# The second attention split in two stages a period apart, and the experts' layers in one row

### What does this kernel compute?

```python
x = x + ln(first(ln(x)))
x = x + ln(second(ln(x)))

def first(x):                          # H 16, Dh 64
    q, k, v = x @ Wq, silu_conv4(x @ Wk), silu_conv4(x @ Wv)
    q, k = group_rms(q) * qnw, group_rms(k) * knw
    cum = cumsum(log_sigmoid(x @ Wf + bf), axis=1)
    s = q @ k.T / 8 + cum[:, None] - cum[None, :]        # per head, causal
    o = softmax(s) @ v
    return (o / rms(o) * onw * silu(x @ Wg)) @ Wo

def second(x):                         # 16 heads of 8
    h = rms(x, n1_w)
    q, k, v = rms(h @ wq.T), rms(h @ wk.T), h @ wv.T
    ao = softmax_causal(q @ k.T * 8 ** -0.5) @ v @ wo.T
    x = x + ao_with_first_32_channels_zero
    xf = rms(x, n2_w)
    w = top2(softmax(xf @ gate_w.T))                      # four experts
    o0 = gelu(xf @ e0_up.T) @ e0_down.T
    o1 = (silu(xf @ e1_w1.T) * (xf @ e1_w2.T)) @ e1_down.T
    o2 = gelu(gelu(gelu(xf @ e2_l1.T) @ e2_l2.T) @ e2_l3.T) @ e2_l4.T
    o3 = gelu(gelu(xf @ e3_down.T) @ e3_up.T) @ e3_out.T
    return x + sum_of(w_i * o_i)_with_first_32_channels_zero
```

### What was edited?

Block B is split. A new block C holds the output projection of the first attention, the residual and norms, and the second attention's projections, root, pads, their turning and their copies. Block B, now one sequence behind, begins with the scores; block E is two behind, so the pipeline has 36 periods where it had 35. `x1` is doubled. On TensorE the second attention's scores and values now stand among the projections of the first, the turning of the pads goes to the end of the period, after the gate logits, and the experts' layers e2a to e3b stand in one row ahead of the units of keys and queries, with e2c after the first two units. The gate projections g00 and g01 go behind `attend_a(4)`. The value unit v11 is computed a period later, in the period that uses it. On the vector engine the routing weights go to the start of the period, the pads and the first norm behind the residual sum. The scalar engine's order follows.

```diff
-WORK = ([("A", "cum"), ("A", "k00"), ("A", "k01"), ("A", "k10"), ("A", "k11"), ("B", "kpT"), ("B", "qpT")]
-        + [("A", n) for n in ("kT0", "qT0", "kT1", "qT1", "kT2", "qT2", "kT3", "qT3")]
-        + [("B", "oB0"), ("B", "oB1"), ("B", "aT"), ("E", "down0"), ("E", "down1"), ("B", "wo0"), ("B", "wo1"),
-           ("A", "g00"), ("A", "g01"), ("A", "g10"), ("A", "g11"), ("X", "xT"), ("X", "gate_logits"), ("B", "xfT"),
+WORK = ([("A", "q00"), ("A", "k00"), ("A", "cum"), ("A", "k01"), ("A", "q01"), ("A", "k10"), ("C", "qk"), ("A", "q10"),
+         ("A", "k11"), ("A", "q11")]
+        + [("A", n) for n in ("kT0", "qT0", "kT1", "qT1", "kT2", "qT2")]
+        + [("B", "oB0"), ("B", "oB1"), ("A", "kT3"), ("A", "qT3"), ("B", "aT"), ("E", "down0"), ("E", "down1"),
+           ("B", "wo0"), ("B", "wo1"),
+           ("A", "g00"), ("A", "g01"), ("A", "g10"), ("A", "g11"), ("X", "xT"), ("X", "gate_logits"), ("C", "kpT"), ("C", "qpT"),
+           ("B", "xfT"),
            ("B", "route"), ("B", "e1a"), ("B", "e1b"), ("X", "v00"), ("X", "v01")])
-SPARE = [("A", "q00"), ("E", "e2a"), ("B", "attn_out"), ("E", "e3a"), ("E", "e2b"), ("B", "hT"), ("B", "qkv0"), ("B", "qkv1"),
-         ("A", "q01"), ("A", "q10"), ("A", "q11"), ("E", "e0"), ("X", "v10"), ("X", "v11")]
+SPARE = [("C", "attn_out"), ("B", "outB0"), ("C", "hT"), ("A", "v11"), ("B", "outB1"), ("C", "vv"), ("X", "v10")]
 ATTENTION = [("B", f"B{p}") for p in range(PAIRS)] + [("A", f"A{p}") for p in range(PAIRS)]
-SCORES = [("E", "e3b"), ("E", "e2c")] + ATTENTION + [("A", "yTa"), ("A", "yTb")]
+SCORES = (ATTENTION[:PAIRS] + [("E", n) for n in ("e2a", "e3a", "e0", "e2b", "e3b", "e2c")] + ATTENTION[PAIRS:]
+          + [("A", "yTa"), ("A", "yTb")])
 TURNED = ["kT0", "qT0", "kT1", "qT1", "kT2", "qT2", "kT3", "qT3", "yTa", "yTb"]
-BLOCKS_AHEAD = {"X": 2, "A": 1, "B": 0, "E": -1}
+BLOCKS_AHEAD = {"X": 2, "A": 1, "C": 0, "B": -1, "E": -2}
...
             def square_b(seg):
-                pool.wait_ge(qk_copied.sem, seg.of(qk_copied, TT))
-                pool.wait_ge(h1_lo.sem, seg.of(h1_lo, 0))
+                pool.wait_ge(*used(seg, "qk"))
+                if "E" in seg.offset:
+                    pool.wait_ge(h1_lo.sem, seg.at("E", h1_lo, 1))
...
             def copy_outT_b(seg, half):
+                bank, slot, _ = work_of(seg, f"outB{half}")
                 act.wait_ge(*multiplied(seg, f"B{4 * half + 3}"))
-                act.activation(outT_b[:, 2 * half:2 * half + 2, :].rearrange("p g t -> p (g t)"), out_banks[half][:],
-                               ACT.Copy).then_inc(outT_b_ready.sem, 1)
+                if "C" in seg.offset:
+                    act.wait_ge(o_gated.sem, seg.at("C", o_gated, 3))
+                act.activation(outT_b[:, 2 * half:2 * half + 2, :].rearrange("p g t -> p (g t)"), bank[:], ACT.Copy)\
+                   .then_inc(work_freed[slot], 1)
 
...
-            def copy_qk(t):
-                def stage(seg):
-                    bank, slot = filled(seg, f"qkv{t}")
-                    if t == 0:
-                        act.wait_ge(k_lo.sem, seg.of(k_lo, 0))
-                        act.wait_ge(q_lo.sem, seg.of(q_lo, 0))
-                    act.activation(qk[:, t].rearrange("p a h d -> p (a h d)"), bank[:, 0:2 * D], ACT.Copy)\
-                       .then_inc(qk_copied.sem, 1)
-                return "B", stage
-            def copy_v(t):
-                def stage(seg):
-                    bank, slot, _ = work_of(seg, f"qkv{t}")
-                    act.activation(vb[:, t, :, 0:DB], bank[:, 2 * D:3 * D].rearrange("p (h d) -> p h d", d=DB),
-                                   ACT.Copy).then_inc(work_freed[slot], 1)
-                return "B", stage
+            def copy_qk(seg):
+                bank, slot = filled(seg, "qk")
+                act.wait_ge(k_lo.sem, seg.of(k_lo, 0))
+                act.wait_ge(q_lo.sem, seg.of(q_lo, 0))
+                act.activation(qk[:].rearrange("p t a h d -> p (t a h d)"), bank[:], ACT.Copy).then_inc(work_freed[slot], 1)
+
+            def copy_v(seg):
+                bank, slot = filled(seg, "vv")
+                act.activation(vb[:, :, :, 0:DB], bank[:, 0:TT * D].rearrange("p (t h d) -> p t h d", t=TT, d=DB),
+                               ACT.Copy).then_inc(work_freed[slot], 1)
...
-            run(act, project_q("q00"), gelu_of("e2a", h2a), tanh_kg_of("k00"), tanh_kg_of("k01"), gelu_of("e3a", h3a),
-                gelu_of("e2b", h2b), ("B", copy_hT), tanh_kg_of("k10"), copy_qk(0), copy_qk(1), copy_v(0), copy_v(1),
-                project_q("q01"), tanh_kg_of("k11"), project_q("q10"), project_q("q11"), gelu_of("e0", h0),
-                gelu_of("e3b", h3b), gelu_of("e2c", h2c), ("B", fetch_exp), ("B", copy_k_pads), ("B", copy_q_pads),
-                attend_b(0, 1, 2, 3, 4, 5), turn("kT", k_turned, 0), turn("qT", q_turned, 0), attend_b(6, 7),
-                turn("kT", k_turned, 1), ("B", lambda s: copy_outT_b(s, 0)),
-                turn("qT", q_turned, 1), turn("kT", k_turned, 2), turn("qT", q_turned, 2), ("B", lambda s: copy_outT_b(s, 1)),
-                turn("kT", k_turned, 3), turn("qT", q_turned, 3), attend_a(0, 1), ("B", copy_aT), attend_a(2, 3),
-                tanh_kg_of("g00"), tanh_kg_of("g01"), ("B", keep_head),
-                attend_a(4), tanh_kg_of("g10"), tanh_kg_of("g11"), attend_a(5), ("X", copy_xT), attend_a(6),
-                ("X", gate), ("B", copy_xfT), attend_a(7), ("B", tanh_e1), ("B", route), ("B", hi_e1), ("B", keep),
-                v_unit(0), v_unit(1), v_unit(2), ("A", turned_y), v_unit(3), ("B", fetch_gelu))
+            run(act, project_q("q00"), tanh_kg_of("k00"), attend_b(0, 1), tanh_kg_of("k01"), project_q("q01"), attend_b(2, 3),
+                ("C", copy_hT), tanh_kg_of("k10"), ("C", copy_qk), attend_b(4, 5), project_q("q10"),
+                ("B", lambda s: copy_outT_b(s, 0)), tanh_kg_of("k11"), project_q("q11"), attend_b(6, 7),
+                ("A", lambda s: tanh_of_v(s, 3)), ("E", fetch_gelu), gelu_of("e2a", h2a), gelu_of("e3a", h3a),
+                ("B", lambda s: copy_outT_b(s, 1)), gelu_of("e0", h0), gelu_of("e2b", h2b), ("C", copy_v), gelu_of("e3b", h3b),
+                turn("kT", k_turned, 0), turn("qT", q_turned, 0), gelu_of("e2c", h2c), ("E", fetch_exp),
+                turn("kT", k_turned, 1), turn("qT", q_turned, 1), turn("kT", k_turned, 2), turn("qT", q_turned, 2), attend_a(0),
+                turn("kT", k_turned, 3), attend_a(1), turn("qT", q_turned, 3), ("B", copy_aT), attend_a(2, 3),
+                ("B", keep_head), attend_a(4), tanh_kg_of("g00"), tanh_kg_of("g01"),
+                attend_a(5), tanh_kg_of("g10"), tanh_kg_of("g11"), ("X", copy_xT), attend_a(6),
+                ("X", gate), ("C", copy_k_pads), ("C", copy_q_pads), ("B", copy_xfT), attend_a(7), ("B", tanh_e1), ("B", route), ("B", hi_e1), ("B", keep),
+                v_unit(0), v_unit(1), v_unit(2), ("A", turned_y))
...
-                dve.wait_ge(x1_copied.sem, seg.of(x1_copied, 0))
+                x1 = x1s[seg.offset["C"] % 2]
+                if seg.offset["C"] >= 2:
+                    dve.wait_ge(x1_copied.sem, seg.at("C", x1_copied, -1))
...
-            run(dve, ("A", take_cum), gelu_lo("e2a", h2a), silu_kg("k00"), sum_qk("q", 0, 0), ("B", stats_of_o),
-                sum_qk("k", 0, 0), ("B", layernorm_o), ("B", stats_of_b), silu_kg("k01"), ("B", layernorm_b),
-                gelu_lo("e3a", h3a), ("B", split_hT), gelu_lo("e2b", h2b), silu_kg("k10"), sum_qk("k", 0, 1), ("B", root_b),
-                sum_qk("q", 0, 1), silu_kg("k11"), ("B", pads), sum_qk("k", 1, 0), sum_qk("q", 1, 0), sum_qk("q", 1, 1),
-                sum_qk("k", 1, 1), ("A", root_qk), ("A", lambda s: scale_qk(s, 0)), turn("kT", k_turned, 0),
-                turn("qT", q_turned, 0), ("A", lambda s: scale_qk(s, 1)), turn("kT", k_turned, 1), turn("qT", q_turned, 1),
-                gelu_lo("e0", h0), turn("kT", k_turned, 2), turn("qT", q_turned, 2),
-                turn("kT", k_turned, 3), turn("qT", q_turned, 3), gelu_lo("e3b", h3b), ("B", outputs_b), gelu_lo("e2c", h2c),
-                ("E", route_weights), copy(0), ("X", stats_x), copy(1), ("E", lambda s: mix(s, (0, 1, 2, 3))),
-                ("E", stats_of_out), ("B", first_norm), copy(2), ("E", finish), ("B", residual_b), ("X", layernorm_x),
-                silu_kg("g00"), silu_kg("g01"), copy(3),
-                ("B", normalize_b), silu_kg("g10"), silu_kg("g11"), copy(4), ("X", split_xT), copy(5),
-                ("X", gates), ("B", split_xfT), ("A", lambda s: sum_o(s, 0)), copy(6), ("B", route), ("B", swiglu),
-                ("A", lambda s: sum_o(s, 1)), copy(7), ("X", gates_log_first), ("A", lambda s: sum_o(s, 2)), ("A", root_o),
-                ("A", scale_o), silu_v(0), silu_v(1), silu_v(2), ("X", gates_log_rest), ("A", split_y), silu_v(3))
+            run(dve, silu_kg("k00"), ("A", take_cum), sum_qk("q", 0, 0), ("E", route_weights), ("C", stats_of_o),
```

(142 more changed lines are left out.)

33 lines of the change are left out of this document (15 added, 18 removed).

### What does the profiler show before the change?

The page is one execution under the profiler, slowest core; times in us unless marked ns, Lnnn a source line. Parts: engine busy times, 40 slices in busy tenths (PEclk is TensorE's granted clock), DMA queues, the critical chain, the costliest instruction groups (busy, mean ns, idle before and its releaser), DMA issues. The chain is left out here.

```text
span 3300.4 us, 59809 instructions
## 1 busy us (share of the span) xinstructions
PE 2754.4 (83%) x21888; PEld 1805.8 (55%) x21888; DVE 2298.5 (70%) x5922; ACT 1517.3 (46%) x2720; POOL 1209.5 (37%) x1761
## 2 busy tenths in 40 slices
PE   0788888888888888888888888888888888888875
PEld 0455556555556555556555556555556555556553
DVE  5567776767776767767767777777767667777664
ACT  0345544455544455544445544545544445544443
POOL 2333433343333343434343434333334333434331
PEclk9889988898888889989888889989989889989887
DMA  3111101111101111101111101111101111101110
GB/s 109 45 43 42 33 19 45 42 45 45 30 19 45 43 45 45 39 9 45 43 45 45 36 13 45 43 45 45 42 9 43 43 45 45 42 10 42 42 43 4
DMA packets 125114, 128.43 MB, mean 39 GB/s; under 512 B 30484, under 2 KB 111768, under 8 KB 124568
## 3 DMA queue, kind: packets, MB, share of 16 engines
q1 hardware_dynamic: 100248, 74.22, 8.1%
q0 software_dynamic: 24576, 50.38, 5.7%
HBM read 18.85 MB, written 4.98 MB: 7 GB/s over the span
## 5 line engine op out<-in xcount | busy, mean ns | idle before, releaser
L802 ACT ACTIVATE probs<-scores 128x768 f32<-128x768 f32 x512 | 410.8, 810 | 366.8 <-PE scores L1538 236.9
L763 ACT ACTIVATE tanh_a<-work 128x512 f32<-128x512 f32 x256 | 152.9, 597 | 463.9 <-PE work L1462 462.4
L1462 PE MATMUL work<-w_k,xh 128*128 128x512 f16 x1024 | 305.5, 380 | 0.0
L1536 PE MATMUL scores<-arena 128*128 128x256 f16 (+1 forms) x1024 | 260.4, 264 | 0.0
L1099 DVE SCALAR_TENSOR_TENSOR arena<-tanh_a,work 128x512 f32<-128x512 f32 x256 | 171.9, 682 | 116.3 <-ACT tanh_a L763 115.0
L1634 PE MATMUL scores<-mask,identb 128*128 128x384 bf16 x512 | 175.1, 436 | 92.6 <-ACT kTb L860 91.9
L1537 PE MATMUL scores<-q,k 70*128 70x256 f16 (+3 forms) x1024 | 249.8, 265 | 0.0
L693 POOL DMA_DIRECT2D q<-o_sb x128 | 70.0, 547 | 428.0 <-ACT o_sb L792 428.0
L1150 DVE TENSOR_TENSOR arena<-work,arena 128x512 f16<-128x512 f32 x128 | 88.2, 689 | 197.7 <-ACT arena L786 195.6
L1552 PE MATMUL pv<-vs,probs 128*128 128x65 f32 x1024 | 220.2, 300 | 0.0
L1551 PE MATMUL pv<-vs,probs 128*128 128x65 f32 x1024 | 218.8, 299 | 1.4 <-ACT probs L802 1.4
(11 more groups left out here) (327 smaller groups left out, 7235.5 us busy)
## 6 DMA issues: line engine op xcount, KB each, us to landing
arena<-arena SPq DMA_DIRECT2D x512, 64.0 KB, 2.6
arena<-o_sb POOLq DMA_DIRECT2D x512, 64.0 KB, 2.5
k<-arena SPq DMA_DIRECT2D x256, 64.0 KB, 2.6
q<-o_sb POOLq DMA_DIRECT2D x256, 64.0 KB, 2.4
x_load<-in_L_attn_x SPq DMA_DIRECT2D x32, 128.0 KB, 2.1
x_keep<-in_L_attn_x SPq DMA_DIRECT2D x32, 128.0 KB, 2.1
out<-x_keep SPq DMA_DIRECT2D x32, 128.0 KB, 1.8
arena<-in_L_attn_kconv_w SPq DMA_DIRECT2D x1, 2048.0 KB
```

What stands on the lines that cost most here:

```text
L763: act.activation(tanh_a[:, n % 2, :], bank[:], ACT.Tanh, scale=0.5).then_inc(tanh_kg.sem, 1)
L802: act.activation(probs[kept][:], score_banks[slot][:, :, 0:3 * P], ACT.Exp).then_inc(scores_read[slot], 1)
L1462: last = pe.matmul(out_ap, lhs(a, j), rhs(b, j), start=start and n == 0, stop=stop and n == total - 1)
L1536: pe.matmul(dst, k1[:, i, p, keys], q1[:, i, p, toks], start=True, stop=False)
```

### How long did it take before?

| | |
|---|---|
| time, median of 3 runs | 3297.29 us (3288.96 to 3297.96) |
| the profiled execution's own time | 3302.2 us |
| its span in the trace | 3300.4 us |
| mean granted clock of TensorE | 0.896 |
| TensorE busy | 2754.4 us (83%) |
| vector engine busy | 2298.5 us (70%) |
| scalar engine busy | 1517.3 us (46%) |
| GpSimd busy | 1209.5 us (37%) |

### What was predicted before the run?

TensorE was taken to pace the 99.40 us period. Regaining 9.6 us less 5 us of new waits and 2 us of clock nets 2.6 us times 32 periods: 3297 - 83 + 10 = 3224 us, range 3120 to 3310.

### Did it help?

The edit cost 1.7% of the run time.

| | before | after |
|---|---|---|
| time, median | 3297.34 us | 3350.64 us (3346.61 to 3352.67) |
| ratio to before, 95% interval | 1 | 1.0166 (1.0146 to 1.0186) |
| span in the trace | 3300.4 us | 3350.8 us |
| mean granted clock of TensorE | 0.896 | 0.890 |

What follows compares the result with a forecast made beforehand.

Steps and rivals of the forecast that it cites:

- The first wait: TensorE's 3.0 us stop per period for the second attention's key copies; claimed to go, as the pads get a period of lead.
- 2 us of clock: Clock loss estimated per period at the experts' row and the routing, beside the 5 us of new waits there.
- The second wait: TensorE's 2.6 us stop per period for the residual sum, holding the gate projections' banks; claimed to go too.
- 4 us of low clock: Estimated loss per period from matmuls at 1.2 GHz around the two waits; claimed to be regained.
- Some 5 us of new waits: Estimated per period at the experts' row, whose low parts queue on the vector engine, and at the routing, behind the pads' copies.
- The strongest way to slower: Vector engine's chain (root, scaling, expert parts, units) sets the pace: 1.4 us more a period, 3352 us; slower overall had chance 0.20.
- The extra period: One more period at the pipeline's end, where TensorE is busy only 7.71 of 20 us; claimed to cost about 10 us.

### Why was the prediction wrong?

It said faster, 3224 us, and the kernel became 53 us slower; the mean of its 28 full periods is 100.17 us, where it was 98.76. The main cause is the place that the change gave to the pads of the second attention: their turning stands ahead of the turn of the routing input on TensorE, their copies ahead of the routing input's copy and behind the gates' exponential on the scalar engine. The stage from the turn of x to the first value projection, the routing stage, grew from 11.80 to 16.45 us a period. With nothing changed but those two copies put ahead of the exponential the kernel took 3256 us, and with the pads put behind the routing altogether (and the value projections in another order) 3243 us, both faster than the kernel before the change (ratios 0.991 and 0.986). The period's other stages had gained 3.2 us by the change (100.17 - 98.76 - 4.65).

- **The first wait, 3.0 us for the key copies, goes.** It went from the second attention's scores, and came back as 2.4 us ahead of the routing input, for the same copies. The prediction named this place, with the pads' copies before the routing input, and put it together with the experts' row at 5 us of waits and 2 us of clock. The routing stage alone cost 4.65 us. This is the step that failed first: a lead of a period frees the scores of the pads' lateness, but not the bank that the pads sit in.
- **The second wait, 2.6 us for the residual, goes, since a step of attention covers it and the routing weights and the first norm leave the way.** It stayed, at 2.3 us; without the step of attention in front of the gates it was 4.6 us. What left the vector engine's path had not been in the way: before the change that engine waited 1.6 us for TensorE behind the routing weights, and behind the first norm still 0.27 us for GpSimd's root. And the prediction did not read what came in. The statistics of x moved behind the mix of the experts; GpSimd, whose order was kept, makes the root for x ahead of the root that the residual needs, and so that root began 2.05 us after its statistics, where it had begun after 0.08. From the down projections to the gates it took 9.4 us where it had taken 7.5. With the statistics put back this stage lost 1.9 us a period, but the routing stage gained 1.5, and the kernel took 3333 us.
- **4 us of low clock come back with the two waits.** Hardly any did. The stretch of low clock that stood around the second attention before (0.77 over 15.15 us) is gone, but the routing stage went from 0.84 over 11.80 us to 0.58 over 16.40. The time at 1.2 GHz, worked out as twice what is missing to 1.0, is 3.8 us of that stage before and 13.8 after; over the 28 full periods it is 20.5 us a period before and 22.1 after.
- **Some 5 us of new waits come in return for the 5.6 that go.** More came than went: TensorE stood still for 13.2 us a period before and 14.3 after. Of the 5.6 us, 4.7 were still there, in part at another place.
- **The strongest way to slower was the vector engine's chain through root, scaling, experts and units, at 3352 us.** The time is right by chance and the mechanism is wrong. From the last projection of q to the first scores, where this chain was to hold TensorE back, it took 25.2 us before (15.15 and 10.05) and 19.9 after (11.40 and 8.50), though the two do not hold the same work; and with the pads out of the routing the period fell by 3.9 us with the vector engine's work as it was.
- **The extra period costs about 10 us.** It did, in two parts that the prediction did not have: 25.7 us more at the end, 15.5 us less at the start, where the first periods are lighter.

With the pads behind the routing and the statistics put back the kernel took 3218 us, 2.2% (2.0 to 2.35%) less than before and next to the forecast. There 5.2 of the 5.6 us of the two waits are gone, but the time at 1.2 GHz is still 19.3 us a period. So the waits that the split was to save could be saved, and were lost at the places where the pads and the statistics were put down again; the clock did not come back as forecast even then, and that the total comes so near to 3224 us is in part luck.

### What carries over to other kernels?

When work is moved a period ahead of its use, its latency no longer holds up that use, but the bank that it passes through and its place in each engine's fixed order can: look at who takes that bank next and at what stands in front of it on the engine that empties it. Here the scalar engine was idle for 4.2 us, and for the last 2 us of them a copy that could have run stood behind one exponential that could not, and TensorE stood behind the copy. For each chain that is to become shorter, list what enters its engines' order as carefully as what leaves it, GpSimd's small roots included, and check that what leaves was on the path at all: an engine that waits for another right behind a piece of work gains nothing when that piece goes.

### What was not expected of the hardware?

A wait of TensorE cost far more than its length. With the pads' copies put ahead of the gates' exponential, the wait ahead of the routing input fell by about 2 us a period, and the mean period by 3.6 us (100.17 to 96.57), and the granted clock of the routing stage rose from 0.61 to 0.81 on average. But that wait did not start the low clock: in a period of the changed kernel the clock fell to 1.2 GHz at 1519.7 us of the trace, 4 us ahead of the wait for the key copies and 1.5 us behind a wait of 2.39 us ahead of the turn of x. And without any wait in the stage the clock can still be low: with the pads behind the routing TensorE, by its trace, stood still nowhere in that stage, and yet was at 1.2 GHz from 1480 to 1488 in this stretch of four windows:

```profile
1476.80:1480.00 3.20, 3.20 (x26) 3.14 (x27) 0.88 (x2) 1.20 (x2) 2.17 (x1) 0.75 0.02 5
1480.00:1484.00 4.00, 4.00 (x30) 3.69 (x29) 2.95 (x6) 0.86 (x3) 2.20 (x2) 0.50 0.00 0
1484.00:1488.00 4.00, 4.00 (x26) 3.31 (x26) 2.52 (x6) 1.03 (x3) 0.20 (x1) 0.50 0.00 0
1488.00:1493.00 5.00, 5.00 (x41) 3.59 (x41) 4.55 (x10) 2.88 (x4) 2.18 (x2) 0.94 0.02 3
```

It had waited 2.39 us just ahead of the turn of x, and came back to 2.4 GHz only near the value projections. The Trainium skill, "Perfetto Trace Analysis", Matmul Optimizations, says that the matmul engine scales its power with utilization, so that matmuls should run back to back in batches; these rows show a stage that is busy throughout at the lower level all the same.

The wait ahead of the turn of x goes with this. In four of that kernel's 28 periods it was 0.4 us or less, and there the stage took 10.0 us at a clock of 1.00; in the other 24 it was 2.4 to 3.7 us, and the stage took 13.1 to 15.2 us at 0.55 to 0.74. That is no proof, since in those four the clock had been low in the stage before (0.52 to 0.53). With the copies put first the spread is wider: the wait for the key copies was under 0.5 us in every period, and yet the stage took 9.7 to 10.4 us in ten of them, at 1.00, and 15.4 to 17.0 in seven, at 0.50 to 0.56. How much of the 4.65 us that the change cost in this stage is the wait for the key copies, and how much a low clock that an earlier wait had brought, stays open.

Most periods had the same length before and after, 98.8 to 99.6 us (25 of 28 before, 20 of 28 after), although the stages inside differ by up to 4.6 us; the averages part because before had two periods of 95.1 to 95.2 us, while after had eight beyond 101 us, two of them above 105. Why the lengths fall on few values was not tried.
